# Layer norms of a graph and feed-forward network on one core: each block of rows by itself instead of three together

## The chip, the core and the metric

The kernel runs on one core of a Trainium2 chip. A core has five engines that run side by side, each with its own stream of instructions, kept in step by semaphores: TensorE (PE: matrix products and transposes), VectorE (DVE), ScalarE (ACT), GpSimd (POOL) and SyncE (SP, which here only issues transfers). The metric is the time of one execution on the device in microseconds; less is better.

## What is computed

384 nodes with 512 features and 6144 edges pass through four pairs of a graph layer and a feed-forward layer. All are residual and each works on a layer norm of the nodes:

```python
def _layernorm(x, axis=-1, eps=1e-05):
    m = jnp.mean(x, axis=axis, keepdims=True)
    v = jnp.var(x, axis=axis, keepdims=True)
    return (x - m) / jnp.sqrt(v + eps)

edge_index = jnp.stack([src, dst])
x = x + _L0_gnn_ref(_layernorm(x), edge_index, ...)            # attention over edges
x = x + _L0_ffn_ref(_layernorm(x)[None], ...)[0]               # 8 experts, top 2
x = x + _L1_gnn_ref(_layernorm(x), edge_index, edge_attr_64, ...)   # messages with mish
x = x + _L1_ffn_ref(_layernorm(x)[None], ...)[0]               # ternary weights
x = x + _L2_gnn_ref(_layernorm(x), edge_index, ...)            # attention
x = x + _L2_ffn_ref(_layernorm(x)[None], ...)[0]               # 8 experts with capacity
x = x + _L3_gnn_ref(_layernorm(x), edge_index, edge_type_4, edge_weight, ...)
x = x + _L3_ffn_ref(_layernorm(x)[None], ...)[0]               # sinkhorn gates, 8 experts
```

Inside, four more layer norms with a gain and a shift end the first two graph layers and stand twice in the last (ln1 ahead of its feed-forward part, ln2 behind it).

## The kernel before

The nodes lie in SBUF as three blocks of 128 rows (`NT` = 3), one row per partition, 512 features along it: `x[:, t, :]` is block t, `xn` its normalised copy. The products need the features on the partitions, so every layer first turns `xn` into `xT`: twelve transposes of 128x128 (three blocks, four column groups, `KT` = 4) on PE into four PSUM banks, one bank for each column group, then four copies of 128x384, banks 0 and 2 by ACT and 1 and 3 by DVE.

The streams are written out by hand, in program order for each engine; nothing reorders them. The helper `step` issues an instruction that raises a semaphore, and lets its own engine wait for it, so that the next instruction sees the result.

- `norm` on DVE (L991 to L1000): for all three blocks bn_stats (L994) and its aggregation to mean and variance (L995); one instruction that adds epsilon to the three variances (L997, `var_ready`); a wait for `rstd_ready`; three normalisings (L1000), each of which signals `nodes_ready`.
- `deviations` on POOL (L577 to L582): waits for `var_ready`, raises the three columns to the power -1/2 in one instruction (L582), signals `rstd_ready`. Its calls stand in POOL's order among the indirect gathers (L594, L617, L624, L656) and the subtractions of quantising (L641).
- `turn` on PE (L1631 to L1640): waits until `nodes_ready` stands for all three blocks; for each column group k the transposes of the three blocks into bank k, signalling `turned` after each group; then a wait for all four copies (L678 on ACT, L1005 on DVE).
- `affine` on DVE (L1124 to L1136): statistics of all blocks (L1127, L1128), one variance instruction (L1130), three scalings by the gain (L1132), the wait for `rstd_ready`, three finals with the deviation (L1136).

`norm` is called eight times, once ahead of every layer; behind seven of them `turn` follows at once on DVE, in L1 ffn only after the first quantising `quant(0, 0, None)` (L1427), whose result POOL subtracts (L641) before PE turns it. `affine` is called four times; behind three of them comes a `norm` (one of them with a short copy between), behind ln1 a turn of its own. One turn more, of the summed messages of L1 gnn, has no norm: DVE copies the three blocks out of PSUM (L1387), each with a signal to `nodes_ready`, and PE's next product needs the weights W3, which SP loads (L552). Products are issued by `product` (L1653), the router's at L1669.

Of the kernel before, what the change touches and what calls it, by code (L numbers as in the profile page):

```python
# [22 lines left out]
ALU = mybir.AluOpType  # L23
# [5 lines left out]
NT, KT = NODES // P, DIM // P  # L29
# [4 lines left out]
EPS = 1e-5  # L34
# [72 lines left out]
def build(nc, a, out, table0, table3):  # L107
    with ExitStack() as ctx:
# [22 lines left out]
        stats = sb("stats", [P, 6])  # L131
        mv = sb("mv", [P, NT, 2])
        varp = sb("varp", [P, NT])
        rstd = sb("rstd", [P, NT])
        half = sb("half", [P, NT])
# [116 lines left out]
        var_ready, rstd_ready = sem("variance_ready"), sem("deviation_ready")  # L252
        nodes_ready, turned, xT_a, xT_v = sem("nodes_ready"), sem("nodes_turned"), sem("xT_act_half"), sem("xT_dve_half")
# [72 lines left out]
        def row(layer, name, w=1):  # L326
            r = ROWS[layer].index(name)
            return rows[:, r:r + w, :].rearrange("p a b -> p (a b)")
# [232 lines left out]
        def _(pool):  # L561

            step = Steps(pool, pool_s)
# [13 lines left out]
            def deviations(n):  # L577

                for _ in range(n):
                    done[0] += 1  # L580
                    pool.wait_ge(var_ready, done[0])
                    step(pool.tensor_tensor(rstd[:, :], varp[:, :], half[:, :], ALU.pow), rstd_ready)  # L582

            deviations(1)
            pool.wait_ge(pairs_r, 1)
# [399 lines left out]
        def _(dve):  # L985
# [2 lines left out]
            turns = [0]  # L988
            norms = [0]

            def norm(src, dst, signal=None):  # L991

                for t in range(NT):
                    step(dve.bn_stats(stats[:, :], src[:, t, :]))  # L994
                    step(dve.bn_aggr(mv[:, t, :], stats[:, :]))  # L995
                norms[0] += 1
                step(dve.tensor_scalar(varp[:, :], mv[:, :, 1], EPS, None, ALU.add), var_ready)  # L997
                dve.wait_ge(rstd_ready, norms[0])
                for t in range(NT):
                    step(dve.tensor_scalar(dst[:, t, :], src[:, t, :], mv[:, t, 0:1], rstd[:, t:t + 1], ALU.subtract, ALU.mult), signal)  # L1000

            def turn(dst):
                for k in (1, 3):
# [120 lines left out]
            def affine(src, layer, gain, add=None, shift=None, signal=None):  # L1124

                for t in range(NT):
                    step(dve.bn_stats(stats[:, :], src[:, t, :]))  # L1127
                    step(dve.bn_aggr(mv[:, t, :], stats[:, :]))  # L1128
                norms[0] += 1
                step(dve.tensor_scalar(varp[:, :], mv[:, :, 1], EPS, None, ALU.add), var_ready)  # L1130
                for t in range(NT):
                    step(dve.scalar_tensor_tensor(src[:, t, :], src[:, t, :], mv[:, t, 0:1], row(layer, gain), ALU.subtract, ALU.mult))  # L1132
                dve.wait_ge(rstd_ready, norms[0])
                for t in range(NT):
                    dst, other = (src[:, t, :], row(layer, shift)) if add is None else (add[:, t, :], add[:, t, :])
                    step(dve.scalar_tensor_tensor(dst, src[:, t, :], rstd[:, t:t + 1], other, ALU.mult, ALU.add), signal)  # L1136

# [489 lines left out]
        def _(pe):  # L1627
# [2 lines left out]

            def turn(src):  # L1631

                pe.wait_ge(nodes_ready, NT * (turns[0] + 1))
                for k in range(KT):
                    for t in range(NT):
                        last = pe.transpose(bank[k][:, t * P:(t + 1) * P], src[:, t, k * P:(k + 1) * P], ident[:, :])  # L1636
                    last.then_inc(turned, 1)
                turns[0] += 1
                pe.wait_ge(xT_a, 2 * turns[0])
                pe.wait_ge(xT_v, 2 * turns[0])  # L1640
# [613 lines left out]
```

## Time and profile before

| | us |
|---|---|
| three timed runs | 1807.99, 1810.88, 1807.77 |
| their median | 1807.99 |
| the profiled execution | 1814.88 |
| its span in the trace | 1813.2 |
| granted TensorE clock over the span, as a share of 2.4 GHz | 0.881 |

| engine | busy us | share of the span |
|---|---|---|
| PE (products and transposes) | 1465.1 | 81% |
| DVE | 875.4 | 48% |
| ACT | 569.0 | 31% |
| POOL | 406.8 | 22% |

The span runs from the first to the last instruction in the trace. A row of the timeline gives the start and the duration of an instruction, or of several merged ones (x3), and in square brackets how long its engine had stood idle and what ended that. A row of a group gives the count, the busy time and the mean duration, and then the idle time of its engine just ahead of it. L582 is line 582 of the kernel.

### The profile page before, as it was taken

Reading aid. Unit: us, or ns where it says so; the run is one execution under the profiler, and the core shown is the slowest. Engines: PE = TensorE matmul, PEld = TensorE weight load, DVE = VectorE, ACT = ScalarE, POOL = GpSimd, SP = SyncE. Lnnn points to the kernel's source line nnn. Section 1 sums busy time; section 2 is a strip of 40 time slices with the busy share of each in tenths; the row PEclk is TensorE's granted clock in tenths of the full one; section 3 lists DMA queues with packets and bytes.
Section 4 is the critical chain, followed back from the end, with each engine's and each line's share of the span. In section 5 each row is a group of like instructions: output and inputs, shape, how many; then the busy total and the mean of one; then the engine's idle time right before and its main releaser. Section 6 shows DMA issues by size and latency. Waiting matters only on the chain.

```text
span 1813.2 us, 18055 instructions
## 1 busy us (share of the span) xinstructions
PE 1465.1 (81%) x5877; PEld 915.8 (51%) x5878; DVE 875.4 (48%) x1796; ACT 569.0 (31%) x1208; POOL 406.8 (22%) x330
## 2 busy tenths in 40 slices
PE   6788882649899997489999984787595979987699
PEld 3344441637667664245555552454374644874244
DVE  2376675652212112357776625774785222662332
ACT  1154451501111111367777622441130210431010
POOL 1377771000000000635543000332000001730000
PEclk9899996759999998789999987899655989998899
DMA  8777786004675342745445001222001245620122
GB/s 293 286 239 235 235 267 259 30 29 140 209 243 181 133 139 93 165 97 105 100 98 128 0 24 52 70 72 84 0 1 35 94 150 181 191 81 23 47 70 87
DMA packets 117800, 225.03 MB, mean 124 GB/s; under 512 B 13392, under 2 KB 56016, under 8 KB 116960
## 3 DMA queue, kind: packets, MB, share of 16 engines
q1 hardware_dynamic: 78192, 117.03, 19.0%
q0 software_dynamic: 29952, 88.30, 17.8%
q10 hardware_dynamic: 9584, 18.79, 3.1%
q8 instruction: 40, 0.66, 0.1%
q14 instruction: 32, 0.26, 0.0%
HBM read 205.79 MB, written 18.28 MB: 124 GB/s over the span
## 4 chain that ended last, share of the span: by engine, by line
PE 58%; DVE 15%; issue 11%; POOL 6%; DMA 5%; ACT 4%; DVEq 0%; POOLq 0%; SPq 0%; ACTq 0%
PE bank L1653 21%; PE bank L1905 8%; PE bank L2163 5%; PE bank L2121 5%; PE bank L1918 4%; POOL edge_rows L594 3%; PE bank L1705 2%; DMA pair_logits<-logit,pair 2%; PE bank L1939 2%; PE bank L1861 1%; DVE work L1343 1%; PE bank L1636 1%; PE bank L1753 1%; DMA pair_logits_odd<-logit,pair 1%; POOL big L641 1%
## 5 line engine op out<-in xcount | busy, mean ns | idle before, releaser
L582 POOL TENSOR_TENSOR rstd<-varp,half 128x3 f32<-128x3 f32 x12 | 12.5, 1044 | 886.3 <-DVE varp L997 585.3
L1653 PE MATMUL bank<-wring,hold 128*128 128x512 f32 x384 | 177.8, 609 | 7.0 <-DVE hold L1318 7.0
L1653 PE MATMUL bank<-wring,xT 128*128 128x512 f32 x288 | 131.7, 617 | 3.1 <-ACT xT L678 3.1
L1653 PEld LDWEIGHTS bank<-wring,hold 128*128 128x128 f32 x384 | 73.9, 195 | 89.4 <-issue 74.8
L1636 PE MATMUL bank<-ident,xn 128*128 128x128 f32 x96 | 22.5, 425 | 99.9 <-DVE xn L1000 99.9
L1263 DVE SCALAR_TENSOR_TENSOR big<-bank,b1e,big 128x128 f32<-128x128 f32 (+1 forms) x64 | 24.6, 384 | 154.4 <-ACT big L769 154.4
L720 ACT ACTIVATE leak<-bank 128x512 f32<-128x512 f32 x96 | 52.1, 594 | 143.7 <-PE bank L1806 143.7
L1653 PEld LDWEIGHTS bank<-wring,xT 128*128 128x128 f32 x288 | 56.9, 199 | 75.4 <-issue 70.8
L1815 PE MATMUL bank<-leak,wsel 128*8 128x256 f32 x384 | 92.0, 395 | 0.4 <-DVE logit L1060 0.4
L1806 PE MATMUL bank<-ident,edge_rows 128*128 128x128 f32 x384 | 55.9, 292 | 39.5 <-DVE edge_rows L1044 39.5
L2163 PE MATMUL bank<-wring,xT 128*128 128x512 f32 x192 | 87.5, 602 | 0.0
L624 POOL DMA_INDIRECT ring<-message_destination_rows,dstc x48 | 82.3, 1715 | 19.3 <-issue 14.3
L1042 DVE TENSOR_TENSOR edge_rows<-edge_rows 128x1024 f32<-128x1024 f32 x48 | 58.7, 1223 | 42.9 <-DMA edge_rows<-edge_destination_rows,dstc 42.8
L617 POOL DMA_INDIRECT ring<-message_source_rows,srcc x48 | 51.4, 1071 | 121.3 <-PE bank L1980 88.0
L1854 PE MATMUL bank<-ident,eh 128*128 128x128 f32 x144 | 29.5, 376 | 57.9 <-ACT eh L737 42.2
L1905 PE MATMUL bank<-big,wring 128*128 x384 | 67.0, 313 | 9.1 <-issue 9.1
L769 ACT ACTIVATE big<-bank,b1e 128x128 f32<-128x128 f32 (+1 forms) x64 | 25.2, 394 | 153.3 <-PE bank L1905 153.2
L2121 PE MATMUL bank<-mh,em 128*128 128x512 f32 x144 | 70.9, 492 | 2.7 <-DVE ml L1540 2.7
L1636 PEld LDWEIGHTS bank<-ident,xn 128*128 128x128 f32 x96 | 19.4, 225 | 104.0 <-DVE xn L1000 90.2
L1806 PEld LDWEIGHTS bank<-ident,edge_rows 128*128 128x128 f32 x384 | 44.2, 148 | 53.1 <-DVE edge_rows L1044 34.7
L656 POOL DMA_INDIRECT big<-relation_rows,rrow x48 | 53.5, 1115 | 77.5 <-DMA relation_rows<-big 56.3
L1905 PEld LDWEIGHTS bank<-big,wring 128*128 128x128 f32 x384 | 58.1, 200 | 23.6 <-issue 21.2
(327 smaller groups left out, 3258.3 us busy)
## 6 DMA issues: line engine op xcount, KB each, us to landing
wring<-in_L_ffn_W SPq DMA_DIRECT2D x64, 512.0 KB, 4.8
more<-in_L_ffn_W SPq DMA_DIRECT2D x48, 512.0 KB, 5.6
wring<-in_L_ffn_experts SPq DMA_DIRECT2D x16, 512.0 KB, 4.4
wring<-in_L_gnn_W SPq DMA_DIRECT2D x12, 512.0 KB, 5.2
pair_logits<-leak ACTq DMA_DIRECT2D x3, 1536.0 KB, 15.9
pair_logits_odd<-leak ACTq DMA_DIRECT2D x3, 1536.0 KB, 20.6
big<-pair_logits SPq DMA_DIRECT2D x3, 1536.0 KB, 13.6
edge_rows<-pair_logits_odd SPq DMA_DIRECT2D x3, 1536.0 KB, 16.8
```

The lines of the kernel that those rows point to most:

```text
L594: pool.indirect_dma_start(out=edge_rows[:, e % RING0, w, :], out_offset=None, in_=rows0[w], in_offset=bass.IndirectOffsetOnAxis(ap=nodes[: ...
L624: pool.indirect_dma_start(out=ring1[:, slot, :], out_offset=None, in_=rows1[1], in_offset=bass.IndirectOffsetOnAxis(ap=dstc[:, n:n + 1], a ...
L656: pool.indirect_dma_start(out=gather[:, e % RING, :], out_offset=None, in_=table3, in_offset=bass.IndirectOffsetOnAxis(ap=rrow[:, e:e + 1] ...
L1042: dve.tensor_tensor(z, z, edge_rows[:, slot, 1, :], ALU.add).then_inc(z_sum, 1)
L1636: last = pe.transpose(bank[k][:, t * P:(t + 1) * P], src[:, t, k * P:(k + 1) * P], ident[:, :])
L1653: last = pe.matmul(out, lhs(k), rhs(k), start=(k == 0), stop=(k == n - 1))
L1806: last = pe.transpose(bank[2 * (e % 2) + h // 4][:, h % 4 * P:(h % 4 + 1) * P], edge_rows[:, e % RING0, 0, h * P:(h + 1) * P], ident[:, :])
L1815: last = pe.matmul(bank[4][0:HEADS, 0:2 * P], wsel[:, h, :], leak[:, p % 2, h, :], start=(h == 0), stop=(h == HEADS - 1))
L1905: last = pe.matmul(out, slots[j // 2, q][:, k, j % 2 * P:(j % 2 + 1) * P], rhs, start=(k == 0), stop=(k == KT - 1))
L1918: last = pe.matmul(bank[b][:, :], act2[:, j % 2, i * P:(i + 1) * P], slots[j // 2, 2][:, j % 2, :], start=(j == 0), stop=(j == JT0 - 1), s ...
L2121: last = pe.matmul(bank[t][:, :], lhs, part[:, n % 4, :], start=(n, p) == (0, 0), stop=(n, p) == (ET - 1, 1), skip_group_check=True)
L2163: last = pe.matmul(bank[2 + n % 6][:, :], tile(xT, k, t), wslot(slot, 2)[:, k % 2, :], start=(k == 0), stop=(k == KT - 1))
```

## The change

Every norm is now worked by blocks. A helper `moments` takes the statistics of one block and adds epsilon to its variance at once, with a signal of its own; POOL raises one column to the power for each signal; DVE waits for the first column, normalises the first block, takes the moments of the third, and so on, always one block ahead with the moments. PE's `turn` waits for one block at a time and transposes its four column groups; the signals that a bank is complete come with the last block. In `affine` moments and scaling of a block stand together, and each final waits for its own column. The arithmetic is the same.

```diff
             def deviations(n):
                 for _ in range(n):
-                    done[0] += 1
-                    pool.wait_ge(var_ready, done[0])
-                    step(pool.tensor_tensor(rstd[:, :], varp[:, :], half[:, :], ALU.pow), rstd_ready)
+                    for t in range(NT):
+                        done[0] += 1
+                        pool.wait_ge(var_ready, done[0])
+                        step(pool.tensor_tensor(rstd[:, t:t + 1], varp[:, t:t + 1], half[:, t:t + 1], ALU.pow), rstd_ready)
...
+            def moments(src, t):
+                step(dve.bn_stats(stats[:, :], src[:, t, :]))
+                step(dve.bn_aggr(mv[:, t, :], stats[:, :]))
+                step(dve.tensor_scalar(varp[:, t:t + 1], mv[:, t, 1:2], EPS, None, ALU.add), var_ready)
+
             def norm(src, dst, signal=None):
-                for t in range(NT):
-                    step(dve.bn_stats(stats[:, :], src[:, t, :]))
-                    step(dve.bn_aggr(mv[:, t, :], stats[:, :]))
+                moments(src, 0)
+                for t in range(NT):
+                    if t + 1 < NT:
+                        moments(src, t + 1)
+                    dve.wait_ge(rstd_ready, NT * norms[0] + t + 1)
+                    step(dve.tensor_scalar(dst[:, t, :], src[:, t, :], mv[:, t, 0:1], rstd[:, t:t + 1], ALU.subtract, ALU.mult), signal)
                 norms[0] += 1
-                step(dve.tensor_scalar(varp[:, :], mv[:, :, 1], EPS, None, ALU.add), var_ready)
-                dve.wait_ge(rstd_ready, norms[0])
-                for t in range(NT):
-                    step(dve.tensor_scalar(dst[:, t, :], src[:, t, :], mv[:, t, 0:1], rstd[:, t:t + 1], ALU.subtract, ALU.mult), signal)
...
             def affine(src, layer, gain, add=None, shift=None, signal=None):
                 for t in range(NT):
-                    step(dve.bn_stats(stats[:, :], src[:, t, :]))
-                    step(dve.bn_aggr(mv[:, t, :], stats[:, :]))
+                    moments(src, t)
+                    step(dve.scalar_tensor_tensor(src[:, t, :], src[:, t, :], mv[:, t, 0:1], row(layer, gain), ALU.subtract, ALU.mult))
                 norms[0] += 1
-                step(dve.tensor_scalar(varp[:, :], mv[:, :, 1], EPS, None, ALU.add), var_ready)
-                for t in range(NT):
-                    step(dve.scalar_tensor_tensor(src[:, t, :], src[:, t, :], mv[:, t, 0:1], row(layer, gain), ALU.subtract, ALU.mult))
-                dve.wait_ge(rstd_ready, norms[0])
-                for t in range(NT):
+                for t in range(NT):
+                    dve.wait_ge(rstd_ready, NT * (norms[0] - 1) + t + 1)
                     dst, other = (src[:, t, :], row(layer, shift)) if add is None else (add[:, t, :], add[:, t, :])
                     step(dve.scalar_tensor_tensor(dst, src[:, t, :], rstd[:, t:t + 1], other, ALU.mult, ALU.add), signal)
...
             def turn(src):
-                pe.wait_ge(nodes_ready, NT * (turns[0] + 1))
-                for k in range(KT):
-                    for t in range(NT):
+                for t in range(NT):
+                    pe.wait_ge(nodes_ready, NT * turns[0] + t + 1)
+                    for k in range(KT):
                         last = pe.transpose(bank[k][:, t * P:(t + 1) * P], src[:, t, k * P:(k + 1) * P], ident[:, :])
-                    last.then_inc(turned, 1)
+                        if t == NT - 1:
+                            last.then_inc(turned, 1)
```

## Rows read from the trace of the kernel before

**Rows 1.** The page, part 1: busy time, share of the span, instructions.

```profile
PE 1465.1 (81%) x5877; PEld 915.8 (51%) x5878; DVE 875.4 (48%) x1796; ACT 569.0 (31%) x1208; POOL 406.8 (22%) x330
```

**Rows 2.** The page, part 4: the chain that ended last, by engine.

```profile
PE 58%; DVE 15%; issue 11%; POOL 6%; DMA 5%; ACT 4%; DVEq 0%; POOLq 0%; SPq 0%; ACTq 0%
```

**Rows 3.** The page, part 5: the transposes of xn, all eight turns.

```profile
L1636 PE MATMUL bank<-ident,xn 128*128 128x128 f32 x96 | 22.5, 425 | 99.9 <-DVE xn L1000 99.9
```

**Rows 4.** By tile, the powers and finals of rstd: duration ns min/median/max, first and last start.

```profile
L582 POOL TENSOR_TENSOR rstd<-varp,half x12: 848/856/1457, 11.3 to 1703.1; 128x3 f32<-128x3 f32 x12
L1136 DVE SCALAR_TENSOR_TENSOR x<-hold,rstd,x x9: 752/752/752, 369.3 to 1699.1; 128x512 f32<-128x512 f32 x9
```

**Rows 5.** The timeline of the third norm and its turn, ahead of L1 gnn.

```profile
703.41 0.69 DVE L994 BATCH_NORM_STATS2 stats<-x 128x6 f32<-128x512 f32 x1
...
706.24 0.17 DVE L997 TENSOR_SCALAR varp<-mv 128x3 f32<-128x3 f32 x1
706.56 0.85 POOL L582 TENSOR_TENSOR rstd<-varp,half 128x3 f32<-128x3 f32 x1 [330.71 <-DVE varp L997]
707.52 1.71 DVE L1000 TENSOR_SCALAR xn<-x,mv,rstd 128x512 f32<-128x512 f32 x3 [1.10 <-POOL rstd L582]
...
709.28 2.82 PE L1636 MATMUL bank<-ident,xn 128*128 128x128 f32 x12 [8.02 <-DVE xn L1000]
710.22 0.49 ACT L678 ACTIVATE xT<-bank 128x384 f32<-128x384 f32 x1 [11.93 <-PE bank L1636]
710.93 0.56 DVE L1005 COPY xT<-bank 128x384 f32<-128x384 f32 x1 [1.70 <-PE bank L1636]
...
712.21 0.56 DVE L1005 COPY xT<-bank 128x384 f32<-128x384 f32 x1 [0.72 <-PE bank L1636]
...
712.87 2.05 PE L1653 MATMUL bank<-wring,xT 128*128 128x512 f32 x2 [0.77 <-ACT xT L678]
```

**Rows 6.** The timeline of the first `affine`, from its variance on.

```profile
366.73 0.17 DVE L1130 TENSOR_SCALAR varp<-mv 128x3 f32<-128x3 f32 x1
366.93 2.33 DVE L1132 SCALAR_TENSOR_TENSOR hold<-hold,mv,rows 128x512 f32<-128x512 f32 x3
366.98 1.46 POOL L582 TENSOR_TENSOR rstd<-varp,half 128x3 f32<-128x3 f32 x1 [79.91 <-DVE varp L1130]
```

**Rows 7.** Groups on POOL by shape: its memsets of three columns and of one.

```profile
L566 POOL MEMSET half<- 128x3 f32 x1 | 0.1, 101 | 0.1
L566 POOL MEMSET two<- 128x1 f32 x1 | 0.1, 99 | 0.1
```

**Rows 8.** The first turn: ACT's table load; the loads of Wv, by line.

```profile
15.14 1.28 ACT L678 ACT_TABLE_LOAD   x1 [14.98 <-PE bank L1636]
...
L552 SPq DMA_DIRECT2D wring<-in_L_gnn_Wv x2: 525/526/526, 4.2 to 4.7; - x2
...
DMA to landing us min/median/max: 10.3/10.7/11.0
```

**Rows 9.** The timeline of POOL: its first subtraction in L1 ffn.

```profile
1134.83 3.42 POOL L641 TENSOR_TENSOR big<-big 128x1536 f32<-128x1536 f32 x1 [8.75 <-DVE big L1423]
```

**Rows 10.** The aggregate's turn: transposes and product; then stretches of 1 us (DMA share next to last).

```profile
1067.62 2.26 PE L1636 MATMUL bank<-ident,hold 128*128 128x128 f32 x12 [2.24 <-DVE hold L1387]
...
1070.64 1.62 PE L1653 MATMUL bank<-xT,wring 128*128 128x384 f32 x2 [0.76 <-ACT hold L678]
...
1069.00:1070.00 1.00, 0.87 (x5) 0.47 (x3) 0.28 (x2) 0.65 (x2) 0.00 (x0) 0.50 0.83 322
1070.00:1071.00 1.00, 0.36 (x1) 0.39 (x2) 0.54 (x1) 1.00 (x1) 0.00 (x0) 0.50 0.06 21
```

**Rows 11.** Stretches of 1 us, third from the right PE's granted clock; a product's start.

```profile
716.00:717.00 1.00, 1.00 (x3) 0.34 (x2) 0.00 (x0) 0.10 (x1) 0.00 (x0) 0.66 0.11 41
...
1482.68 3.75 PE L1653 MATMUL bank<-wring,xT 128*128 128x512 f32 x4 [0.77 <-ACT xT L678]
...
1488.00:1489.00 1.00, 1.00 (x4) 0.52 (x3) 0.00 (x0) 0.00 (x0) 0.00 (x0) 0.95 0.00 0
```

## Prediction

> **What bounds the kernel now.** I read the page first: shares of busy time, chain, costliest groups. PE is busy 81% of the span and DVE 48% [rows 1]; the chain that ended last lies on PE for 58%, on DVE for 15%, on POOL for 6% and in "issue" for 11% [rows 2]. No engine is full, so a layer norm, at which all other engines stand still, is paid in full: PE stood idle 99.9 us ahead of its eight turns of xn, waiting for DVE [rows 3]. Next I read by tile what touches rstd: twelve powers (eight in `norm`, four in `affine`) of 848 to 1457 ns, median 856, and the finals of `affine`, 752 ns each [rows 4].
>
> Then one norm in order of time, the third [rows 5]. It starts at 703.41 and the first product behind it at 712.87: 9.46 us, in three parts. DVE: three times a statistic and its aggregation (0.945 us each), then the variance plus epsilon at 706.24, 2.83 after the start. POOL: the power starts 0.32 behind the variance, takes 0.85, and DVE starts normalising 0.11 later, at 707.52; three steps of 0.58 end at 709.23, which is 5.82 after the start. The turning: PE starts 0.05 later, ACT's first copy 0.94 behind PE, DVE's last starts at 712.21, ends at 712.77, and the product comes 0.10 behind it: 3.59 us from PE's start.
>
> **The change, part by part.**
>
> *The norm on DVE.* The new order is m0, m1, n0, m2, n1, n2 (m = statistics and variance of a block, n = normalising). A block's m takes 0.945 for statistic and aggregation and 0.20 for its variance (0.17 of work and 0.03 to the next instruction, 366.73 to 366.93 in `affine` [rows 6]), 1.145 in all. From the norm's start: m1 ends at 2.29; the first power starts at 0.945 + 0.32 = 1.27 and ends at 2.12, so n0 starts at 2.29 without a wait. m2 runs 2.87 to 4.01, n1 4.01 to 4.56. The third power starts at 3.81 + 0.32 = 4.13, ends at 4.98; n2 starts at 5.09 and ends at 5.64. Against 5.82 that is -0.18 only: three variances instead of one cost 0.40, and the last power is still waited for.
> The trace has no power of one column and none beside a bn_stats or a normalising. From below: POOL's memset of one column takes 0.10 as that of three does (0.101) [rows 7]; at 0.10 the power is done before n1 ends, n2 starts at 4.59 and the norm ends at 5.14 (-0.68). From above: beside DVE's scalings the same power took 1.45 instead of 0.85 [rows 6]. In that case the third power ends 0.6 later and the norm at 6.24 (+0.42). Were the third power held up only until n1's end at 4.56, and 0.75 from there as it ended 0.75 behind the first scaling [rows 6], the norm would end at 5.97 (+0.15). Fixed cost carries a small instruction on POOL (three columns and one alike in the memsets), so I stay near 0.85, and between -0.18 and +0.15 I take 0 per norm.
>
> The Trainium skill ("SBUF — State Buffer", section "SBUF: two separate sides") says that DVE and GpSimd share a port pair as an exclusive lock, held for the whole instruction by whichever comes first, the other blocking. By the first half of that the power beside n1 waits, which is the +0.15 case: 8 x 0.15 = 1.2 us more than my sum. By the second half a power under way would hold back DVE's next two-input scaling; here the three scalings beside a power took 2.33 like any three of 0.75 with 0.03 between [rows 4, 6], and the trace disagrees.
>
> *The turning.* PE now waits for a block, not for all. Blocks 0 and 1 (four transposes each) are turned beside m2, n1 and the last wait; a transpose follows the one before by (2.82 - 0.42) / 11 = 0.22, with the 0.42 of one from its group's mean [rows 3, 5], so four take 0.87, and there are 1.7 us between n0 and n1, 1.1 between n1 and n2. The signals for the copies all come in the last block: the first two transposes sooner behind PE's start (0.94 - 0.44 = 0.50), the others one transpose apart instead of three. Now the copies set the pace: ACT 0.50 to 0.99 and 1.02 to 1.51; DVE's first, which followed six transposes at 1.65, follows two at 1.65 - 4 x 0.22 = 0.77 and ends at 1.33, its second runs 1.36 to 1.92; the product comes at 2.03. Against 3.59: -1.56.
>
> *Where this reaches the end.* The same pattern stands at six norms (this one, and those whose powers start at 375.0, 1266.6, 1376.0, 1476.4 and 1703.1, the last in [rows 4]; from first statistic to product they agree within 0.1): behind each, PE goes straight into products or the router, whose weights had landed. 6 x -1.56 = -9.36.
> The first norm: ACT loads its function table behind the first signal, 1.28 us [rows 8]. Only the first signal's 0.44 counts: -0.44. The weights of its first product were issued at 4.2 and 4.7 and landed 10.3 and 11.0 later, by 15.7, before the new start at about 17.3 [rows 8].
> The norm of the fourth layer (L1 ffn) has quantising between norm and DVE's copies; PE's next work waits for POOL's subtraction, which runs from 1134.83 to 1138.25 while xT is copied by 1135.7 [rows 9]. The turn is hidden there: 0.
> The turn of the aggregate (no norm: DVE copies three blocks, signalling each) would gain about 1.2, from 1067.62 to 1070.64 now; but the DMA engines are 83% busy until 1070 with the W3 weights that this product needs, and 6% after [rows 10]. It can start at 1070.1: -0.5.
>
> *`affine`, four times.* Three variances instead of one: +0.40. The power is hidden already (the scalings end 2.36 behind the variance, POOL 1.54) and the last stays so: behind its variance come one scaling and two finals, 3 x 0.78 = 2.33, against a power of 1.45 after 0.25 [rows 6]. Were that cover gone, each would cost what the power runs over. 4 x 0.40 = +1.6. One of them (ln1) signals its blocks to a turn, of the usual form: -1.56.
>
> *Queues.* POOL's two more powers per norm stand ahead of nothing that is due: between a norm's powers POOL has no other work, and its gathers and subtractions wait for products of the same norm. Nothing on SP's queue is moved. DVE's wait for the power now stands three times; behind the first and second stand m2 and n2, which also need DVE alone.
>
> *Sum:* -9.36 - 0.44 - 0.5 + 1.6 - 1.56 = -10.3 us, with the norms' own time at 0.
>
> *PE's clock.* Each norm leaves PE idle long enough for its granted clock to fall to 0.5 (1.2 GHz). Behind the third norm it stays there until 716.7 (the second from 716 shows 0.66), 3.8 us into the products; behind the norm ahead of the L3 graph layer until 1488.05 (0.95), 5.4 us into them [rows 11]; in three more places it is 3.6 to 4.6, the mean of the five 4.3. Products now start sooner, but some 5 us of idling remain before the first transposes, and these are few until the products, so I leave the fall as it is. When the rise comes is open, and a low-clock microsecond costs half of itself: were all of six or so rises 5.4 behind the products, + 6 x 1.1 / 2 = +3.3; were all at 3.6, -2.1. A product that starts sooner need not bring its rise forward by as much, so I add +0.9, 0.3 later for each of six.
>
> -10.3 + 0.9 = -9.4. The profiled run took 1814.88 (span 1813.2 and 1.7 around it); one like it would take 1805.5. The three timed runs have their median at 1807.99, 6.9 lower; the sum removes waits that each of them holds, so the same difference applies: 1807.99 - 9.4 = **1798.6**.
>
> **Rivals.**
> *A: PE's clock takes the gain back.* The products start sooner but the rise does not, or the scattered transposes shift it later. By the bound above +3.3, with the slow power (8 x 0.42 = +3.4) on top: 1807.99 - 10.3 + 6.7 = 1804.4, the edge of no change; later rises still would bring it to 1806. For it: the rises differ by 1.8 us between places. Against it: all six would have to be late at once. 7 in 100.
> *B: powers and DVE's work exclude each other altogether.* Then each power stands in series: three times 0.85 + 0.25 of hand-over (0.15 to POOL, 0.11 back [rows 5]) beside 5.17 of DVE work (3 x 1.145 + 3 x 0.58) is 8.47 instead of 5.82, 8 x 2.65 = +21.2, less 10.3: 1818.9, slower by 0.6%. It decides from an added 10.3 / 8 = 1.3 us per norm. For it: the power stretched to 1.45 in `affine`. Against it: DVE's scalings there did not stretch. 5 in 100.
> *C: the power of one column is cheap.* -0.68 per norm and the rest as summed: 1807.99 - 10.3 - 5.4 = 1792.3. For it: a power works element by element. 13 in 100.
> My forecast: 75 in 100, its own range 1794 to 1804.
>
> **How the numbers follow.** Range: 1793.0 to 1804.0; it leaves out A, B, the end of C and the edges of the forecast, some 2 in 10. About 0.2%, 3.6 us, is what a measurement of this kernel tells from no change. Faster by more (below 1804.4): forecast and C, 0.87 with a little of the forecast's edge in "same"; same 0.08; slower 0.05.
>
> **What would show it.** After: product behind a norm 7.9 us after its first bn_stats instead of 9.46; PE's idling before xn transposes well under 99.9; the last n ending 5.6 to 6.0 after the start; affine from first statistic to last final 0.4 longer; POOL's powers 36, each near 0.85 if alone. Wrong it would be if the powers stretch past 1.2 us each, if bn_stats or normalisings stretch beside them, or if low-clock stretches behind the turns grow past 5.4 us.

## The result, and the profile after

| | median us | runs | lowest to highest |
|---|---|---|---|
| before | 1811.67 | 20 | 1805.62 to 1818.75 |
| changed | 1800.12 | 20 | 1789.22 to 1809.17 |

The ratio is 0.9933 with a 95% interval of 0.9917 to 0.9949: of 1811.67 us that is 12.1 us less, between 9.2 and 15.0. The profiled execution took 1804.42 us, its span 1802.7, at a mean granted clock of 0.885 (before 1814.88, 1813.2 and 0.881).

The page of the changed kernel, first part 1 (as [rows 1]), then part 4 (as [rows 2]), then two groups of part 5:

```profile
PE 1470.0 (82%) x5877; PEld 912.9 (51%) x5878; DVE 877.5 (49%) x1820; ACT 569.1 (32%) x1208; POOL 435.2 (24%) x354
...
PE 58%; DVE 16%; issue 10%; DMA 6%; POOL 4%; ACT 4%; SPq 0%; DVEq 0%; POOLq 0%; ACTq 0%
...
L583 POOL TENSOR_TENSOR rstd<-varp,half 128x1 f32<-128x1 f32 x36 | 30.2, 838 | 862.2 <-DVE varp L996 862.2
...
L1639 PE MATMUL bank<-ident,xn 128*128 128x128 f32 x96 | 26.3, 434 | 81.0 <-DVE xn L1005 81.0
```

The work is the same but for 24 more variances on DVE and 24 more powers on POOL. PE's idle time ahead of the transposes of xn fell from 99.9 us [rows 3] to 81.0. That is more than the kernel gained, since the first transposes start sooner by more than the products behind them do. The powers have their mean at 838 ns, which seems to be the 0.85 of three columns. By tile it is not:

```profile
L583 POOL TENSOR_TENSOR rstd<-varp,half x36: 549/844/1132, 8.8 to 1694.6; 128x1 f32<-128x1 f32 x36
```

The shortest power takes 0.549 us, the longest 1.132. Which powers are short, the timeline of the third norm shows (as [rows 5]; start, duration, engine, line, operation, and in brackets the idle time before it and what ended it):

```profile
704.81 0.69 DVE L994 BATCH_NORM_STATS2 stats<-x 128x6 f32<-128x512 f32 x1
...
705.94 0.69 DVE L994 BATCH_NORM_STATS2 stats<-x 128x6 f32<-128x512 f32 x1
...
706.05 0.55 POOL L583 TENSOR_TENSOR rstd<-varp,half 128x1 f32<-128x1 f32 x1 [324.09 <-DVE varp L996]
...
707.08 0.55 DVE L1005 TENSOR_SCALAR xn<-x,mv,rstd 128x512 f32<-128x512 f32 x1
...
707.19 0.84 POOL L583 TENSOR_TENSOR rstd<-varp,half 128x1 f32<-128x1 f32 x1 [0.58 <-DVE varp L996]
...
707.68 1.12 PE L1639 MATMUL bank<-ident,xn 128*128 128x128 f32 x4 [5.02 <-DVE xn L1005]
...
708.80 0.55 DVE L1005 TENSOR_SCALAR xn<-x,mv,rstd 128x512 f32<-128x512 f32 x1
...
708.90 0.84 POOL L583 TENSOR_TENSOR rstd<-varp,half 128x1 f32<-128x1 f32 x1 [0.88 <-DVE varp L996]
...
709.40 2.18 PE L1639 MATMUL bank<-ident,xn 128*128 128x128 f32 x8 [0.60 <-DVE xn L1005]
...
709.86 0.55 DVE L1005 TENSOR_SCALAR xn<-x,mv,rstd 128x512 f32<-128x512 f32 x1 [0.52 <-POOL rstd L583]
...
712.51 2.04 PE L1657 MATMUL bank<-wring,xT 128*128 128x512 f32 x2 [0.93 <-ACT xT L679]
```

The norm starts at 704.81. The first power runs beside a bn_stats and takes 0.55. The second and third start 0.1 behind the start of a normalising and take 0.84; they end at 708.03 and 709.74, each 0.40 behind the end of that normalising. DVE waits 0.52 for the third. The last normalising ends at 710.41, 5.60 after the start (before 5.82), the product comes at 712.51, 7.70 after it (before 9.46), and between the two lie 2.10 instead of 3.64. The last two waits of the chain are the power and the copies of the last block.

The same local reading at every place of the profiled execution, from first statistic on:

| place | before | after | saved |
|---|---|---|---|
| six norms, to the first product, each | 9.46 to 9.51 | 7.69 to 7.74 | 1.77 |
| first norm, to the first product | 9.56 | 9.04 | 0.52 |
| L1 ffn norm, to its last normalising | 5.83 | 5.60 | 0.23 |
| `affine`, to its last final, each of four | 7.73 | 8.10 | -0.37 |
| ln1 with its turn, to the product | 11.37 | 10.35 | 1.02 |
| aggregate's turn, DVE's first copy to the product | 5.22 | 4.00 | 1.22 |

`affine` in the same timeline view (as [rows 6]), its last scaling and power and the finals:

```profile
371.77 0.75 DVE L1134 SCALAR_TENSOR_TENSOR hold<-hold,mv,rows 128x512 f32<-128x512 f32 x1
371.88 1.05 POOL L583 TENSOR_TENSOR rstd<-varp,half 128x1 f32<-128x1 f32 x1 [0.86 <-DVE varp L996]
...
374.48 2.33 DVE L1139 SCALAR_TENSOR_TENSOR x<-hold,rstd,x 128x512 f32<-128x512 f32 x3
```

The power beside a scaling of 0.75 ends at 372.93, 0.41 behind the scaling's end at 372.52, and the scaling keeps its 0.75. It doesn't always come out so: at ln1 a power was not held back, and the scaling beside it took 0.03 longer.

```profile
1620.51 0.78 DVE L1134 SCALAR_TENSOR_TENSOR hold<-hold,mv,rows 128x512 f32<-128x512 f32 x1
1620.57 0.56 POOL L583 TENSOR_TENSOR rstd<-varp,half 128x1 f32<-128x1 f32 x1 [19.12 <-DVE varp L996]
```

With ln1 taken apart (+0.37 for its `affine`, -1.40 for its turn) the sum is 6 x 1.77 + 0.52 + 0.23 + 1.22 + 1.40 - 4 x 0.37 = 12.5 us. The ratio gives 12.1. Two of the terms, 0.52 and 1.22, hold more than the change's own steps, as told below, so that the agreement is closer than the account behind it.

### The profile page after: what moved, and what is told of

Its sections match the earlier page's. It is cut to its first block, busy times and chain, and to the rows that moved or that the text cites. A ratio compares the mean times of both kernels' runs of the same rounds, so it can differ in the third digit from the quotient of the medians.

```text
span 1802.7 us, 18151 instructions
## 1 busy us (share of the span) xinstructions
PE 1470.0 (82%) x5877; PEld 912.9 (51%) x5878; DVE 877.5 (49%) x1820; ACT 569.1 (32%) x1208; POOL 435.2 (24%) x354
## 4 chain that ended last, share of the span: by engine, by line
PE 58%; DVE 16%; issue 10%; DMA 6%; POOL 4%; ACT 4%; SPq 0%; DVEq 0%; POOLq 0%; ACTq 0%
PE bank L1657 21%; PE bank L1909 7%; PE bank L2167 5%; PE bank L2125 5%; PE bank L1922 4%; PE bank L1709 2%; POOL edge_rows L595 2%; DMA edge_rows<-edge_destination_rows,dstc 2%; PE bank L1943 2%; DVE work L1346 1%; DVE stats L994 1%; PE bank L1757 1%; PE bank L1865 1%; PE bank L1819 1%; POOL big L642 1%
## 5 line engine op out<-in xcount | busy, mean ns | idle before, releaser
L583 POOL TENSOR_TENSOR rstd<-varp,half 128x1 f32<-128x1 f32 x36 | 30.2, 838 | 862.2 <-DVE varp L996 862.2
L1639 PE MATMUL bank<-ident,xn 128*128 128x128 f32 x96 | 26.3, 434 | 81.0 <-DVE xn L1005 81.0
L657 POOL DMA_INDIRECT big<-relation_rows,rrow x48 | 61.9, 1290 | 66.9 <-DMA relation_rows<-big 52.5
L595 POOL DMA_INDIRECT edge_rows<-edge_source_rows,srcc x48 | 54.6, 1137 | 61.0 <-DMA edge_source_rows<-node_rows 46.7
```

What stands on the lines that cost most here:

```text
L595: pool.indirect_dma_start(out=edge_rows[:, e % RING0, w, :], out_offset=None, in_=rows0[w], in_offset=bass.IndirectOffsetOnAxis(ap=nodes[: ...
L657: pool.indirect_dma_start(out=gather[:, e % RING, :], out_offset=None, in_=table3, in_offset=bass.IndirectOffsetOnAxis(ap=rrow[:, e:e + 1] ...
```

## The experiments

The theory (A) was that the turning by blocks carries nearly the whole gain, that the norm's own time on DVE hardly moves, and that a power beside a normalising is held back by it. The rivals were that the cheap small power pays, that powers and DVE's work stretch each other, and that PE's clock takes part of the gain back.

### The turning alone, and the norm alone

The kernel before with the change's `turn`:

```diff
-                pe.wait_ge(nodes_ready, NT * (turns[0] + 1))
-                for k in range(KT):
-                    for t in range(NT):
+                for t in range(NT):
+                    pe.wait_ge(nodes_ready, NT * turns[0] + t + 1)
+                    for k in range(KT):
```

> Only PE's turn goes by blocks; norm, affine and the single power are those of before. Theory (the gain is the overlap of transposes with DVE's last steps and the bunching of the signals): the normalisings come 0.58 apart, but four transposes at 0.22 take 0.87, so PE is the slower and the last block starts 0.05 + 8 x 0.22 = 1.8 behind the end of the first normalising, 0.6 behind the end of the third. From first statistic to product 4.66 + 0.05 + 1.75 + 2.05 = 8.5 us instead of 9.46 (-0.95), at six norms; at ln1, where the finals come 0.78 apart, -1.2; at the aggregate's turn -1.2. In all some -8.5 us, ratio 0.995. Rival (the gain comes from the statistics and powers by block): product still 9.4 behind the first statistic, ratio 1.000.

Median 1795.54 us (6 runs) against 1810.36 before: ratio 0.9911, 0.9882 to 0.9941. The timeline of its third norm, from its start to the product:

```profile
704.13 0.69 DVE L994 BATCH_NORM_STATS2 stats<-x 128x6 f32<-128x512 f32 x1
...
708.24 1.71 DVE L1000 TENSOR_SCALAR xn<-x,mv,rstd 128x512 f32<-128x512 f32 x3 [1.10 <-POOL rstd L582]
...
708.84 2.82 PE L1636 MATMUL bank<-ident,xn 128*128 128x128 f32 x12 [6.85 <-DVE xn L1000]
...
712.59 1.19 PE L1654 MATMUL bank<-wring,xT 128*128 128x512 f32 x1 [0.93 <-ACT xT L678]
```

The product comes 8.46 after the start instead of 9.46. The three normalisings are 0.58 apart and PE needs 2.82 for twelve transposes at the low clock, so PE starts sooner but is then the bound, and ends at 711.66, 1.71 behind the last normalising.

The changed kernel with the `turn` of before:

> Norm, powers and affine go by blocks as in the changed kernel; PE's turn waits for all three blocks as before. Theory: the last normalising ends 5.59 behind the first statistic instead of 5.82 (-0.23), affine 0.37 longer, the turn 3.6 from PE's start to the product; first statistic to product 9.25 instead of 9.47. In all 8 x -0.23 + 4 x 0.37 = -0.4 us, ratio 1.000. Rival (the statistics and powers by block carry the gain): product 7.7 behind the first statistic, ratio 0.993.

Median 1806.75 us (12 runs): ratio 0.9984, 0.9964 to 1.0004. Its third norm starts at 700.58:

```profile
705.62 0.55 DVE L1005 TENSOR_SCALAR xn<-x,mv,rstd 128x512 f32<-128x512 f32 x1 [0.51 <-POOL rstd L583]
...
706.22 2.82 PE L1639 MATMUL bank<-ident,xn 128*128 128x128 f32 x12 [7.78 <-DVE xn L1005]
...
709.81 1.10 PE L1656 MATMUL bank<-wring,xT 128*128 128x512 f32 x2 [0.77 <-ACT xT L679]
```

The norm ends 5.59 after its start and the product comes at 9.23. So locally the norm alone gives 0.23, the turn alone 1.00 and both 1.77: 0.54 more than their sum. The norm by blocks leaves 1.7 us between the first and the second normalising, in which PE's first four transposes end, and PE no longer is the bound. The change's halves belong together, which a sum of two parts tried singly would miss.

In time, the turn alone seemed ahead of the whole change. It was run again, with two others, on one chip with 29 runs of the kernel before (median 1812.32):

> The changed kernel once more, beside the next two runs on one chip. Theory (the time is the sum of the local savings, -12.5 us, and the rest is the drawing of the clock): ratio 0.993, within 0.990 to 0.995.

> Only the turn by blocks, once more (0.9911 with an interval to 0.9941 in the first look, where the local savings sum to -8.6 us or 0.9953). Theory (local savings add up, the surplus of the first look was the drawing of the clock): 0.995, some 4 us slower than the changed kernel beside it. Rival (powers and moments by block cost elsewhere what they save at the norms): 0.991 again, below the changed kernel.

> The changed kernel with the affine norms whole, timed. Theory (3 x 0.37 + 0.39 us less at four places, nothing else): 1.5 us less than the changed kernel beside it, ratio 0.992. Rival (the 1789.04 of its one look is its level): 0.988.

| kernel | median us (12 runs) | ratio | 95% interval |
|---|---|---|---|
| changed | 1798.82 | 0.9929 | 0.9907 to 0.9951 |
| turn alone | 1798.45 | 0.9933 | 0.9908 to 0.9957 |
| changed, `affine` as before | 1799.91 | 0.9939 | 0.9913 to 0.9964 |

The three can't be told apart. The local savings of the turn alone come to 8.6 us, as its expectation says. The first measurement of it (ratio up to 0.9941, so at least 10.7 us) lies beyond that, the second (7.8 to 16.7 us) still includes it. So for this kernel the local sum and the time do not clearly agree, and why is open; its granted clocks were 0.885 to 0.895, those of the changed kernel's 12 runs 0.884 to 0.891. The timelines make the changed kernel 0.77 better than the turn alone in six norms (4.6 us) and 1.5 worse in the four `affine`; a difference of some 3 us is within what these intervals leave open, and it stays open whether the time shows it.

### What holds the power back

In the changed kernel only DVE's second wait is changed: it asks for all three powers, so that the third has DVE idle beside it.

```diff
-                    dve.wait_ge(rstd_ready, NT * norms[0] + t + 1)
+                    dve.wait_ge(rstd_ready, NT * norms[0] + (t + 1 if t != 1 else NT))
```

> The changed kernel, but DVE waits for the third power before it normalises the second block, so no normalising stands beside that power. Theory A (a normalising under way holds POOL's power back until its end; the power itself takes 0.55): the third power takes 0.55 instead of 0.84, the second still 0.84 beside the first normalising; the last normalising ends 5.8 behind the first statistic instead of 5.59, because DVE now stands still for the power. Theory B (the first power is short for another reason, such as POOL's code being at rest; a second and third always take 0.84): the third power stays at 0.84 and the norm ends at 6.1.

One execution, 1801.7 us. Its third norm on POOL and DVE:

```profile
702.24 0.55 POOL L583 TENSOR_TENSOR rstd<-varp,half 128x1 f32<-128x1 f32 x1 [324.87 <-DVE varp L996]
703.37 0.84 POOL L583 TENSOR_TENSOR rstd<-varp,half 128x1 f32<-128x1 f32 x1 [0.58 <-DVE varp L996]
705.08 0.55 POOL L583 TENSOR_TENSOR rstd<-varp,half 128x1 f32<-128x1 f32 x1 [0.87 <-DVE varp L996]
...
705.74 1.13 DVE L1005 TENSOR_SCALAR xn<-x,mv,rstd 128x512 f32<-128x512 f32 x2 [0.80 <-POOL rstd L583]
```

The third power has no normalising beside it and takes 0.55; the second still has one and keeps 0.84. So one column costs 0.55 and the normalising adds the rest. How much of a power can pass beside a normalising shows where one starts late in it, at a norm of the run with `affine` as before (below), whose normalising runs from 1457.47 to 1458.02:

```profile
1457.88 0.55 POOL L584 TENSOR_TENSOR rstd<-varp,half 128x1 f32<-128x1 f32 x1 [0.88 <-DVE varp L997]
```

It started 0.14 ahead of the end, was not lengthened, and ended 0.41 behind it. So the first 0.14 of a power of 0.55 passes and the other 0.41 comes behind the normalising. At this norm DVE's operations are the same length in both kernels: it is POOL that is held back. Giving the power its room is no gain, as the last normalising ends at 5.88 instead of 5.60.

The opposite order, all statistics first and only then the waits and normalisings, in the changed kernel:

```diff
-                moments(src, 0)
                 for t in range(NT):
-                    if t + 1 < NT:
-                        moments(src, t + 1)
+                    moments(src, t)
+                for t in range(NT):
                     dve.wait_ge(rstd_ready, NT * norms[0] + t + 1)
```

> The changed kernel with all three moments ahead of the three normalisings; powers and turn by blocks. Theory (a power beside statistics is free, beside a normalising it is held back; behind close normalisings PE's transposes are the bound): the first two powers take 0.55, the third about 0.8; the last normalising ends 5.15 behind the first statistic instead of 5.59, but PE needs 0.87 for four transposes at the low clock, so the last block starts at 5.8 and the product stands at 7.85, no sooner than the 7.7 of the changed kernel. Rival (DVE's end alone sets the product): 7.3.

One execution, 1794.04 us. A norm whose first statistic starts at 1252.91:

```profile
1254.16 0.55 POOL L583 TENSOR_TENSOR rstd<-varp,half 128x1 f32<-128x1 f32 x1 [19.54 <-DVE varp L996]
...
1256.31 1.82 DVE L1004 TENSOR_SCALAR xn<-x,mv,rstd 128x512 f32<-128x512 f32 x3
1256.42 1.06 POOL L583 TENSOR_TENSOR rstd<-varp,half 128x1 f32<-128x1 f32 x1 [0.58 <-DVE varp L996]
1256.91 2.82 PE L1638 MATMUL bank<-ident,xn 128*128 128x128 f32 x12 [6.20 <-DVE xn L1004]
...
1260.67 1.19 PE L1656 MATMUL bank<-wring,xT 128*128 128x512 f32 x1 [0.93 <-ACT xT L679]
```

Two powers stand beside bn_stats and take 0.55; the third starts with the normalisings and takes 1.06, to 1257.48, and DVE loses only 0.11 to it (three normalisings in 1.82 instead of 1.71). DVE ends 5.22 after the start, 0.38 sooner than in the changed kernel, but the product comes at 7.76, no sooner: the twelve transposes are bunched again and PE is the bound, as in the turn alone. The changed kernel stands where the two bounds meet.

### `affine` as before

The changed kernel with `affine` whole and one power of three columns for each of its calls; the norms as changed.

```diff
 def affine(src, layer, gain, add=None, shift=None, signal=None):
     for t in range(NT):
-        moments(src, t)
-        step(dve.scalar_tensor_tensor(src[:, t, :], ...))
+        step(dve.bn_stats(stats[:, :], src[:, t, :]))
+        step(dve.bn_aggr(mv[:, t, :], stats[:, :]))
+    step(dve.tensor_scalar(varp[:, :], mv[:, :, 1], EPS, None, ALU.add), var_ready)
+    for t in range(NT):
+        step(dve.scalar_tensor_tensor(src[:, t, :], ...))
```

> The changed kernel with the four affine norms as before: one variance instruction and one power of three columns behind all statistics. Theory (three variances cost 0.12 us more each than the one, the powers are hidden in either form): first statistic to last final 7.73 us instead of 8.10 at all four; the eight norms stay at 5.59. Rival (the affine's longer time comes from POOL's powers, 1.05 beside the scalings): the four stay above 8.0. The time as a whole falls by 1.5 us, less than one look can show.

One execution, 1789.04 us. The four calls take 7.73 again, the norms 5.59 or 5.60 but for the third with 5.97, and the three-column power takes 1.45 as in [rows 6]. The 0.37 is thus the price of three variances for one, and that part of the change is a loss locally, as summed; the timed runs above don't show it.

### PE's clock

In both kernels PE comes out of a norm at half its clock. Two stretches of 1 us of the changed kernel, with the product at 712.51 (columns: share of PE, PEld, DVE, ACT and POOL busy, PE's granted clock, DMA share, GB/s):

```profile
716.00:717.00 1.00, 1.00 (x3) 0.43 (x2) 0.00 (x0) 0.19 (x1) 0.00 (x0) 0.50 0.03 10
717.00:718.00 1.00, 1.00 (x4) 0.47 (x3) 0.00 (x0) 0.98 (x2) 0.00 (x0) 0.86 0.00 0
```

A mean of 0.86 between levels of 0.5 and 1 puts the rise at 717.3, 4.8 behind the product, where it was 3.8 behind before [rows 11]. What the low clock costs was tried by giving PE transposes of the identity into an unused bank, in seven turns: eight behind the norm's first variance and three behind its first and third block.

```diff
+def spin(n):
+    for _ in range(n):
+        pe.transpose(bank[7][:, 0:P], ident[:, :], ident[:, :])
 def turn(src, norm=None):
+    if norm is not None:
+        pe.wait_ge(var_ready, NT * norm + 1)
+        spin(8)
     for t in range(NT):
         ...
+        if norm is not None and t != 1:
+            spin(3)
```

> The changed kernel with transposes of the identity into a bank that nobody reads: eight from the first block's variance on, three behind the first block and three behind the last, in seven of the eight turns of xn (not in that of L1 ffn). Theory (the clock's rise behind a turn waits for PE's work, not for a time since the norm): PE's granted clock rises earlier, within about 2 us of the first product instead of 3.5 to 5.5, first statistic to product stays 7.7, and 6 x 2.5 / 2 = 7 us are saved against the changed kernel: ratio to the kernel before 0.989. Rival (the rise is bound to the products alone): the same 3.5 to 5.5 us, ratio 0.993 as the changed kernel.

Median 1783.70 us (6 runs): ratio 0.9836, 0.9809 to 0.9864. PE from the third norm (first statistic at 699.74) to its product, then PE's clock in three stretches:

```profile
700.89 1.97 PE L1636 MATMUL bank<-ident 128*128 128x128 f32 x8 [3.30 <-DVE varp L996]
702.65 1.07 PE L1646 MATMUL bank<-ident,xn 128*128 128x128 f32 x4
703.51 0.85 PE L1636 MATMUL bank<-ident 128*128 128x128 f32 x3
704.33 2.17 PE L1646 MATMUL bank<-ident,xn 128*128 128x128 f32 x8
706.29 0.68 PE L1636 MATMUL bank<-ident 128*128 128x128 f32 x3
707.43 1.95 PE L1666 MATMUL bank<-wring,xT 128*128 128x512 f32 x4 [0.46 <-ACT xT L679]
```

```profile
705.00:706.00 1.00, 1.00 (x6) 0.66 (x5) 0.33 (x1) 0.10 (x1) 0.00 (x0) 0.50 0.07 23
706.00:707.00 1.00, 0.98 (x6) 0.73 (x4) 0.79 (x2) 0.94 (x3) 0.00 (x0) 0.66 0.00 0
707.00:708.00 1.00, 0.57 (x2) 0.36 (x3) 0.63 (x2) 0.57 (x1) 0.00 (x0) 1.00 0.00 0
```

The clock rises at 706.7, ahead of the product at 707.43 (7.69 after the start, unchanged), and the first products run at 2.4 GHz. Two other norms have their product at 7.45, since there the rise comes within the transposes. Between the ratios of this kernel and of the changed one lie 0.0097 or 17.6 us; by their intervals it is some 12 to 23.

The low clock behind the products explains only a part of that. In the changed kernel's profiled execution the rise comes 4.8, 4.4, 3.0 and 5.5 us behind the product at the third, fifth, seventh and eighth norm, 17.7 in all, which costs half, 8.9 us. Behind the first norm the clock is up in the changed kernel, and with PE kept busy it is low there for 3.4 us. Behind the two norms ahead of a router (the second and sixth) it stays at 0.50 for over 9 us in the changed kernel, and with PE kept busy it is up for the first 1 to 2 us and falls again. From one norm's first statistic to the next one's, the two profiled executions (spans 1802.7 and 1786.2) differ by 4.7 us behind the second norm, 5.2 behind the third, 3.0 and 2.7 behind the last two, and by 1.0 or less behind the others. So the saving is not seven equal shares, and how the rest of it comes about is not shown.

The same in the kernel before (twelve such transposes behind the one variance):

```diff
+    if norm is not None:
+        pe.wait_ge(var_ready, norm + 1)
+        spin(12)
     pe.wait_ge(nodes_ready, NT * (turns[0] + 1))
```

> The kernel before, with twelve transposes of the identity behind the variance in seven of its eight turns of xn, and nothing else of the change. Theory (what keeping PE busy saved in the changed kernel is the low clock behind the turns, which the kernel before has as well): transposes and products behind the norms rise to the high clock sooner, the turn shortens where the clock is up, some -9 us, ratio 0.995 (0.993 to 0.997). Rival (it helps only together with the turn by blocks): within 2 us of the kernel before.

Median 1788.73 us (6 runs): ratio 0.9886, 0.9853 to 0.992. PE at its third norm, whose first statistic starts at 696.08, and the stretch with the rise:

```profile
701.96 1.97 PE L1643 MATMUL bank<-ident,xn 128*128 128x128 f32 x12
...
704.69 17.83 PE L1660 MATMUL bank<-wring,xT 128*128 128x512 f32 x41 [0.76 <-ACT xT L678]
...
702.00:703.00 1.00, 1.00 (x6) 1.00 (x6) 0.00 (x0) 0.11 (x1) 0.00 (x0) 0.55 0.02 6
```

The rise at 702.9 shortens the turn too: product 8.61 after the start instead of 9.46, and 3.8 us of low clock are gone behind it, 0.85 + 1.9 = 2.75 us for this norm. The norms are not alike here either: the product comes 8.34 to 8.94 after the start at five of the seven, but 9.52 at the sixth norm, where 9.51 stood before. The ratio is 0.0114 or 20.7 us better than 1 (14 to 27 by its interval). So this gain does not need the change. Both sizes were expected at half or less of what they were.

Last, both together: `affine` whole, and PE kept busy also ahead of the two norms that follow an `affine` and in ln1's turn.

```diff
-            turn(y)
+            turn(y, (24, 14))
-            turn(xn)
+            turn(xn, (25, 20), (26, 8))
```

> The changed kernel with the affine norms as before, and with PE kept busy also from an affine's variance on where a turn or a norm follows (20 transposes of the identity ahead of two norms, 14 ahead of the turn behind ln1), beside those of the run that kept it busy in the norms. Theory: -1.5 us for the affines, and 1 to 3 us at each of the three places from a clock that is up sooner: 1778 to 1782 where the run without these had 1783.7, ratio 0.981. Rival (the clock is up by then anyway): ratio 0.983.

Median 1778.25 us (6 runs; before 1809.61): ratio 0.9837, 0.9805 to 0.987. In the profiled execution ln1's product starts at 1604.23, 10.18 after its first statistic, at full clock; with `affine` whole and PE left idle it was 9.96 and 10.00, the 9.96 at half the clock. Against the 0.9836 with PE kept busy alone nothing can be told; the expectation (ratio 0.981) and its rival (0.983) both lie in the interval, and it stays open whether `affine` and ln1 add anything. These two are the fastest kernels measured.

## Why the prediction was right or wrong

**The time.** 1798.6 with 1793 to 1804 was said, -9.4 us on the before of that day; -12.1 (9.2 to 15.0) was measured, and the median of 1800.12 lies in the range. The kernel before had 1811.67 in these runs against 1807.99 in the three that the prediction went by. Its 20 runs span 13 us, and in 17 others its time follows the mean clock: 1803.11 at 0.890, 1817.86 at 0.880, on the average 1.6 us for 0.001. Three runs fix such a base to a few microseconds.

**The turning**, -1.56 six times: last normalising to product went from 3.64 to 2.10, -1.54. The step held, and with it that PE has its gap between the blocks; the turn alone shows what happens without the gap (-1.00).

**The norm on DVE.** 0 was taken between -0.18 and +0.15, -0.23 was measured at seven norms and -0.26 at the first: 1.9 us. The step that failed is "Fixed cost carries a small instruction on POOL, so I stay near 0.85": a power alone costs 0.55 for one column and 0.85 for three, 0.15 for each column more. The memsets [rows 7] were the wrong neighbour: their time does not grow from one column to three, that of a power does. The other half of the step, "held up only until n1's end and 0.75 from there", had the right mechanism and the wrong tail: 0.40. The 0.75 was that of a power of three columns, which takes 0.85 alone; of one column, 0.55 alone, 0.40 are left behind the DVE operation. With 0.40 behind the normalising's end at 4.56, 0.11 of hand-over and 0.55, it is 5.62, and 5.60 was measured. Short power and hold nearly cancel against the nominal case of 0.85, and so the step came out near. Rival C was half true: the power is cheap, but its place beside a normalising takes back most of the gain (-0.23 instead of -0.68).

The Trainium skill ("SBUF — State Buffer", section "SBUF: two separate sides") has the first comer hold the shared ports for its whole instruction; on DVE's side it names operations in a two-port mode and those with two SBUF inputs. Its first half mostly agrees: beside a normalising or scaling that started before it, a power ends 0.40 to 0.43 behind the end of it, and without one takes 0.55. The exceptions are the power of 0.56 at ln1 above and those of 1.06 where three normalisings follow at once. By its other half DVE would be held by a power under way, too; normalisings of the changed kernel kept 0.55, one scaling took 0.78 instead of 0.75, and the most that was seen is 0.11 over three normalisings. bn_stats kept 0.69 and powers 0.55 beside each other.

**Rival B**, exclusion altogether (+21 us), fell: in the changed kernel one scaling grew by 0.03 and nothing else on DVE that was read, and with all statistics first 0.11 was lost at seven of the eight norms.

**`affine`**, +0.40 four times: +0.37. Its powers of one column are hidden as the whole one was. **ln1's turn**, -1.56: -1.40. **L1 ffn**: its turn was said to be hidden and only the norm's own 0.23 is seen there; PE's next work comes 16.09 after the first statistic instead of 16.32.

**The first norm**, -0.44: -0.52, near by luck. The step that failed is that the weights of its first product land "by 15.7, before the new start at about 17.3". The new start is 16.60, and what ends PE's wait there is their load:

```profile
16.60 3.75 PE L1657 MATMUL bank<-wring,xT 128*128 128x512 f32 x4 [2.28 <-DMA wring<-in_L_gnn_Wv]
```

The last copy had ended at 16.07, so the load took back some 0.4 of 0.9. When the changed kernel was run again this product came 9.41 after the first statistic, a saving of 0.15.

**The aggregate's turn.** The step that failed is "the DMA engines are 83% busy until 1070 with the W3 weights that this product needs", with its cap of -0.5. From 5.22 to 4.00, -1.22, was measured, but most of that is not the turning. In the kernel before, grouped by line, the loads of that name were issued in two batches, and W3's four are these:

```profile
L552 SPq DMA_DIRECT2D wring<-in_L_gnn_W x4: 468/468/587, 961.7 to 963.3; - x4
```

They were issued over 100 us sooner; the traffic until 1070 was the next two loads, issued at 1065.4 and 1065.8, which are W4's. The changed kernel settles it, by the transposes and the product, then the same two loads with their times to landing:

```profile
1068.76 2.11 PE L1639 MATMUL bank<-ident,hold 128*128 128x128 f32 x12 [0.79 <-DVE hold L1390]
...
1072.01 2.82 PE L1657 MATMUL bank<-xT,wring 128*128 128x384 f32 x8 [1.14 <-ACT hold L679]
...
L552 SPq DMA_DIRECT2D wring<-in_L_gnn_W x2: 368/418/468, 1068.0 to 1068.4; - x2
DMA to landing us min/median/max: 3.8/4.2/4.7
```

The product starts at 1072.01, before the later load has landed at 1073.1: it doesn't need it. The trace gives W3 and W4 one name, and a busy DMA share beside a wait says nothing of whose data it is. The first eight products took 2.82, against 5.02 before: the clock had not fallen there (before it was 0.50 from 1069 [rows 10]).

That clock is also in the -1.22. The run with the norm by blocks and the turn of before has this turn at full clock:

```profile
1062.59 1.53 PE L1639 MATMUL bank<-ident,hold 128*128 128x128 f32 x12 [2.23 <-DVE hold L1390]
1064.88 2.82 PE L1656 MATMUL bank<-xT,wring 128*128 128x384 f32 x8 [0.77 <-ACT hold L679]
```

DVE's first copy starts at 1060.39 there, 4.49 ahead of the product. So of the 1.22 the turn by blocks gives 0.49, and 0.73 is the clock that fell within this turn in the kernel before (5.19 in its run with PE kept busy, where it fell again). The -0.5 of the prediction comes near this 0.49 by luck, as its reason was wrong. In the changed kernel and with the turn alone the clock stayed up here in both runs of each. The 2.2 us that the eight products gain by it stand outside the sum. Why the clock fell in one case and not in another after a wait of the same 2.2 us is open.

**PE's clock**, +0.9: the term was sized for six rises, and the traces show four, as behind the two norms ahead of a router the clock stays low for over 9 us in both kernels. At the other four (third, fifth, seventh and eighth norm) the rise came 3.8, 3.6, 5.4 and 4.0 behind the product before, 4.8, 4.4, 3.0 and 5.5 after: 0.9 later in all, 0.5 us of cost. Behind the aggregate's turn the clock gave 2.2 back. The local sum without any such term is 12.5 and 12.1 was measured, so in the time the term can't be told from zero. Rival A, the gain taken back, did not come. What the prediction left as it was, "some 5 us of idling remain ... so I leave the fall as it is", fits this change as far as the rows show it, and it passed by the larger lever: keeping PE busy in those 5 us gave another 17.6 us.

## What to carry to other kernels

When a step is cut into blocks so that the next engine can start sooner, write out the consumer's time for one block beside the gap between blocks: here 0.87 against 0.58 or 1.7 decided over half a microsecond for each norm, and two halves of the change gave more together than their sum. Ask at every short idle time of PE what clock it comes back at, and price the products behind it, since some dummy transposes there gave 17.6 and 20.7 us in these kernels. Read such places one by one: what one norm shows did not hold for all seven. Before a load is made the bound of a product, follow it by its issue, as loads of different weights may share a name.

## What the runs showed of the hardware that was not expected

- A power on POOL of 128x1 takes 0.55 and of 128x3 0.85 us. Beside a DVE normalising (0.55) or scaling (0.75) that started before it, one of 128x1 mostly ends 0.40 to 0.43 behind the end of that operation and takes 0.84 to 1.13; one of 128x3 takes 1.46 beside scalings and ends 0.76 behind the first [rows 6]. One of 128x1 that started 0.14 ahead of a normalising's end was not lengthened.
- In three runs, all with `affine` as before, the third norm took 5.97 or 5.98 instead of 5.60: DVE's last normalising started 0.5 instead of 0.1 behind the end of the power. Its cause stays open.
- Seven turns of xn with PE idle some 5 us ahead of them cost 17.6 us in the changed kernel and 20.7 in the one before, against the same kernels with dummy transposes in that time. The products started no sooner at the third norm of the changed kernel; what was won there lay behind them.
- Single executions of one kernel spread by 13 to 21 us, with the mean granted clock. Gains of 1 to 4 us can be read in the local times of a timeline, and not in a median of 12 runs.
